# Local attention layers: where the output and value groups stand in the plan of slots

**Profiler page.** The page is one execution under the profiler, slowest core; times in us unless marked ns, Lnnn a source line. Parts: engine busy times, 40 slices in busy tenths (PEclk is TensorE's granted clock), DMA queues, the critical chain, the costliest instruction groups (busy, mean ns, idle before and its releaser), DMA issues.

```text
span 2220.3 us, 30970 instructions; the slowest of 8 cores (2213.7 to 2220.3 us)
## 1 busy us (share of the span) xinstructions
PE 1958.1 (88%) x10248; PEld 785.0 (35%) x10248; DVE 939.5 (42%) x1373; ACT 992.3 (45%) x1307; POOL 677.6 (31%) x765
## 2 busy tenths in 40 slices
PE   5899999989877777799999999788878999999994
PEld 3233333323322222344444444233223443444341
DVE  3555555545566666434112211345662431133113
ACT  0666666765466756443111111466664331222122
POOL 3344443331376656300000001475661010001101
PEclk9999999989988898899999999899999999999997
DMA  8041010120421010244444445300003465456842
GB/s 125 15 124 20 11 20 10 39 39 10 105 76 58 1 58 1 48 67 76 79 67 77 77 79 102 65 17 11 20 1 50 74 109 106 71 108 125 129 72 89
DMA packets 42874, 134.96 MB, mean 61 GB/s; under 512 B 5856, under 2 KB 10080, under 8 KB 40928
## 3 DMA queue, kind: packets, MB, share of 16 engines
q0 software_dynamic: 28496, 98.68, 27.0%
q1 hardware_dynamic: 14224, 34.30, 4.7%
HBM read 206.46 MB, written 16.78 MB: 101 GB/s over the span
## 4 chain that ended last, share of the span: by engine, by line
PE 73%; DVE 7%; issue 7%; DMA 5%; ACT 5%; POOL 2%; DVEq 0%; ACTq 0%; POOLq 0%; SPq 0%
PE PS L853 14%; PE PS L839 13%; PE PS L840 13%; PE PS L748 5%; PE PS L705 5%; PE PS L647 4%; PE PS L683 3%; PE PS L653 2%; PE PS L767 2%; DMA POOL<-w1P 2%; PE PS L754 2%; PE PS L813 2%; PE PS L660 1%; DVE PS L1037 1%; DMA HF<-xT 1%
## 5 line engine op out<-in xcount | busy, mean ns | idle before, releaser
L839 PE MATMUL PS<-HF,POOL 128*128 128x512 bf16 (+1 forms) x1408 | 534.6, 380 | 14.0 <-DMA POOL<-w1P 9.8
L840 PE MATMUL PS<-HF,POOL 128*128 128x512 bf16 (+1 forms) x1408 | 533.9, 379 | 0.0
L853 PE MATMUL PS<-POOL 128*128 128x512 bf16 (+1 forms) x1408 | 319.2, 381 | 3.9 <-DMA POOL<-w2P 3.7
L1181 DVE SCALAR_TENSOR_TENSOR POOL<-PS,SMALL,POOL 128x512 bf16<-128x512 f32 (+1 forms) x176 | 132.1, 751 | 449.2 <-ACT POOL L1416 449.0
L1416 ACT ACTIVATE POOL<-PS,SMALL 128x512 f32<-128x512 f32 (+1 forms) x176 | 121.2, 689 | 430.5 <-PE PS L840 430.4
L1243 ACT ACTIVATE SQT<-PS,DS 128x1024 bf16<-128x1024 f32 (+1 forms) x231 | 251.9, 1122 | 92.8 <-DVE PS L935 51.3
L1651 POOL DMA_DIRECT2D POOL<-w1P x88 | 46.9, 533 | 592.3 <-PE PS L840 555.6
L839 PEld LDWEIGHTS PS<-HF,POOL 128*128 128x128 bf16 (+1 forms) x1408 | 136.7, 97 | 188.4 <-issue 22.9
L853 PEld LDWEIGHTS PS<-POOL 128*128 128x128 bf16 (+1 forms) x1408 | 132.6, 98 | 191.3 <-issue 48.8
L840 PEld LDWEIGHTS PS<-HF,POOL 128*128 128x128 bf16 (+1 forms) x1408 | 137.4, 98 | 165.7 <-issue 1.2
L1619 POOL TENSOR_TENSOR SQT<-SQT,SMB 128x256 bf16<-128x256 bf16 (+1 forms) x144 | 143.7, 1000 | 126.1 <-ACT SQT L1291 125.8
(11 more groups left out here) (161 smaller groups left out, 2611.1 us busy)
## 6 DMA issues: line engine op xcount, KB each, us to landing
POOL<-w1P POOLq DMA_DIRECT2D x88, 512.0 KB, 5.1
POOL<-w2P POOLq DMA_DIRECT2D x32, 704.0 KB, 6.4
XT<-xT SPq DMA_DIRECT2D x4, 2048.0 KB, 11.7
POOL<-CSH SPq DMA_DIRECT2D x16, 512.0 KB, 3.7
x1spill<-XT SPq DMA_DIRECT2D x4, 2048.0 KB, 9.7
XT<-x1spill POOLq DMA_DIRECT2D x16, 512.0 KB, 10.4
outT<-XT SPq DMA_DIRECT2D x8, 1024.0 KB, 4.7
POOL<-wqkD POOLq DMA_DIRECT2D x8, 512.0 KB, 5.2
```

The source lines that it names most:

```text
L839: e.matmul(a[0:aw], w[:, c, 0, 0:aw], rhs, start=c == 0, stop=c == 7)
L840: mm = e.matmul(g[0:aw], w[:, c, 1, 0:aw], rhs, start=c == 0, stop=c == 7)
L853: mm = e.matmul(y, w[0:kw, kk, :], k.MC[0:kw, kk, 512 * half:512 * half + 512], start=kk == 0, stop=kk == NK - 1)
L1181: e.scalar_tensor_tensor(k.MC[0:aw, kk, 512 * half:512 * half + 512], ffn_bank(k, th, i, 0)[0:aw], lnp(k, l, "b1a")[0:aw, kk:kk + 1], gelu ...
```

**Timings so far.**

- time, median of 3: 2220.1 us (2217.98 to 2225.07)
- the profiled execution's own time: 2221.86 us
- its span, slowest core: 2220.3 us
- PE busy: 1958.1 us (88%)
- DVE, ACT, POOL busy: 939.5 (42%), 992.3 (45%), 677.6 us (31%)
- L813, context of the local layers, share of the chain that ended last: 1%
- PE busy in 570 to 720, 720 to 870, 1480 to 1630 us: 112.70, 112.05, 120.82 of 150 us each
- granted clock in the same three stretches: 0.91, 0.89, 0.94

**Reference program.**

```python
# layer 0 (dense): causal attention, 16 heads of 64, then layernorm(x + attn(x))
# then two local layers (HEADS = 8, DIM_HEAD = 64, WINDOW = 512), l = 0, 1:
def _layer(x, wqkv, qs, ksc, wo, lg, lb, w1, b1, w2, b2):
    h = shift_token(x)
    q, k, v = jnp.split(h @ wqkv, 3, axis=-1)          # then to heads
    q = l2norm(q) * qs
    k = l2norm(k) * ksc
    q, k = rotary_xpos(q, k)
    o = local_attention(q, k, v)     # each block of 512 sees itself and the 512 tokens behind
    x = x + o @ wo
    h = shift_token(x)
    h = (h - mu) / jnp.sqrt(var + 1e-05) * lg + lb
    a, g = jnp.split(h @ w1 + b1, 2, axis=-1)
    return x + (a * gelu(g)) @ w2 + b2
# at the end layernorm(x + layers(x))
```

**Patch.**

```diff
     fill = [(n, LGroup("v", b, i)) for b, slots in
-            enumerate(((-6, -5, -4, -3), (6, 7, 8, 9), (27, 28, 29, 30), (45, 46, 47, 48)))
+            enumerate(((-6, -5, -4, -3), (9, 9, 10, 10), (28, 28, 29, 30), (48, 48, 49, 50)))
             for i, n in enumerate(slots)]
-    fill += [(20 * b - 1 + d, LGroup("o", b - 1, d)) for b in (1, 2, 3) for d in range(8)]
+    fill += [(20 * b - 2 + n, LGroup("o", b - 1, d)) for b in (1, 2, 3)
+             for d, n in enumerate((0, 0, 1, 2, 5, 5, 6, 7))]
     for norm in soft_norms(l):
         fill += [(norm.sums, LGroup("sm", norm.t, norm.tag)), (norm.sums + 1, LGroup("sq", norm.t, norm.tag))]
     for n, g in fill:
-        plan[n].insert(1, g)
+        plan[n].append(g)
```

**After the run.** New time over old: 1.0095, so slower.

| | before | after |
|---|---|---|
| time, median | 2219.84 us (4 runs, 2217.98 to 2225.07) | 2242.58 us (4 runs, 2239.62 to 2245.55) |
| ratio to before | | 1.0095, 95% interval 1.008 to 1.0111 |
| span of the slowest core | 2220.3 us | 2244.0 us |
| profiled execution's own time | 2221.86 us | 2245.55 us |

The kernel is slower by 22.7 us; every core's span is longer (2213.7 to 2220.3 before, 2226.9 to 2244.0 after). The changed file has one line more, so L1041 before is L1042 after, L760 is L761, and L767 is L768.

A forecast was written before the change was run, and what follows sets the result against it. TensorE was taken to carry the local layers' time, with waits in rotation slots. Gains of 10 us (23 emptied slots) and 3 us (10 kept fillers), less about 1 us, made 12 us: 2208 us, 8 in 10 between 2189 and 2228.

The forecast's parts named there:

- the change removes it: Local layers: rotation and sum of squares take different banks, ending TensorE's 34.4 us wait for VectorE's steps on the rotation.
- What the wait was worth: Sum of squares behind a mid-slot filler: 34.4 us in 23 cases, 1.5 us each, all on TensorE's path.
- mostly finds it over: In 10 slots keeping their filler, now last, the next group meets the wait later; some 3 us gained in all.
- The exchange over 23 emptied slots: Slots losing their filler: 5.01 us become 2.82 + 1.75 = 4.57 us, gaining 0.44 us each, 10 us over 23.
- the price of the moved work: A value group moved to another slot costs about 1.75 us of its 1.90 us there, as matmuls overlap at edges.
- The emptied slot: A rotation slot without its filler: bound by ScalarE, 2.82 us, against 5.01 us with a value group in it.
- the strongest way to a slower time: Emptied slots leave gaps that lower the clock: exchange gain nil, 2236 us; slower by over 0.3% had chance 0.20.
- some ten falls: Clock falls after gaps in emptied slots, at 1.5 to 2 us each, in the slower case of 2236 us.
- the reason given for holding back the gain: Emptied slots are bound by ScalarE; in layer 0 TensorE waits 34.2 us in 22 cases for exponentials before scores.

**Why the prediction was wrong.**

- **The outcome.** 2208 us was forecast, in 2189 to 2228 us, and faster the likeliest; 2242.6 us was measured. The main cause: the wait that the change was to remove passed to the fillers and the next rotations, which stand in slots where nothing covers it, and the work taken out of 23 slots ran at the lower clock where it was put. In the local layers the same matmuls took 489.3 instead of 472.6 us, and idle time grew from 155.6 to 162.6 us: 23.6 us in all.
- **The step that failed first: "the change removes it".** It was right that rotation and sum of squares would take different banks. The sum of squares had waited 34.4 us for VectorE's two steps on the rotation and afterwards didn't wait for them at all. But with two banks in strict turn, whichever group comes third waits for the rotation's bank. The fillers' waits for it rose from 5.6 to 39.9 us, those of later rotations from 11.0 to 17.8 us. All waits of TensorE for this step together went from 58.4 to 65.6 us.
- **What the wait was worth was read from its end alone.** A filler between rotation and sum of squares ran for 1.0 to 1.9 us while VectorE worked, time that no row of waits lists. With the filler last that cover is gone. With every filler last in its old slot, and nothing else changed, the kernel took 2253.2 us (1.0154), and the waits of sum of squares and fillers for that step rose from 40.0 to 63.4 us. The prediction gave the slots that keep their filler (10 by its count, 9 by the plan) a gain of 3 us, as the next group "mostly finds it over". It did not: five of these slots took 34.3 us in place of 20.6, and together they cost 12 us, as putting those fillers back in the middle showed (2228.8 us, 1.004).
- **The exchange over 23 emptied slots, forecast as a gain of 10 us, was a loss of 9 us, and the term that was too small is the price of the moved work.** The emptied slot was priced about right: 2.82 us in place of 5.01 was forecast, and 2.96 in place of 4.96 us is their mean, 46 us gained in all. For the moved work the sum had 1.75 us, 23 times, at the full clock: 40 us. The slots that got it (32 groups, since 7 came from other slots) took 69.3 us more, 2.2 us a group, though 18 of the groups are outputs of only 4 matmuls and the 1.75 us was that of a value group of 8. At the full clock the 32 would have added some 43 us (an estimate). The rest is the lower clock, at which 45.7 us of their busy time ran instead of 4.8 us, and 9.7 us of waits. With the new slots but the old order in the other rotation slots, idle time in the local layers stayed at 154.8 us and TensorE's busy time rose by 11.9 us.
- **The clock was named as the strongest way to a slower time, with 2236 us, and given too little weight.** That it was at work is shown by filling the gaps: 92 repeated matmuls in the emptied slots took the changed kernel from 2242.6 to 2233.5 us, and its busy time at the 0.5 clock from 139 to 105 us. The same repeats in the kernel before, where those slots were full, made it 25 us slower. The prediction priced the clock at some ten falls of 1.5 to 2 us, 15 to 20 us; there were five more falls (28 instead of 23), and the 34 us more of busy time at half speed are worth some 17 us, an estimate. So this size was about right, and the sum of the forecast had nothing for it. But the way as named, emptied slots alone, gave 9 us and not the 16 us that 2236 us meant; the rest came from the fillers put last.
- **What the clock did.** The granted clock has two levels in these traces, 0.5 and 1.0 (1.2 and 2.4 GHz). In layer 0 of the changed kernel it fell at 771.0 us, after 1.5 us of matmuls and a wait of 2.57 us, and again at 794.9 us, after a wait of 1.59 us, 0.4 us of matmuls and into a wait of 2.35 us. The Trainium skill, "TensorE: Matmul & The Clock Gate", section "A second HAM failure mode: psum-queue depth-cycling", tells of the same: small idle times between groups that cycle through PSUM banks make the clock swing between its two levels, and the loss is in throughput. This case's traces agree: the mean clock of the local layers went from 0.88 and 0.91 to 0.84 and 0.87, and with the new slots alone busy time grew while idle time stayed.
- **ScalarE, the reason given for holding back the gain, was not it.** TensorE's waits for exponentials before its scores fell, in layer 0 from 34.2 to 29.3 us.

The split of the 22.7 us into 12 us (fillers last) and 9 us (new slots) is measured, within about 5 us. In the mean of the 8 cores the new slots added 9.5 us of busy time and no idle time to the local layers, the fillers last 9.1 us of idle and 3.5 us of busy time. How far a gap caused the fall behind it, and the fall the next gap, isn't settled.

**What to carry to other kernels.**

When groups take two buffers in strict turn, a slow reader holds up the group two places on, whichever it is: changing the order picks who waits. Put the independent work between the slow group and the next user of its buffer (ahead of the slow group it was as good here, ratio 0.9989), and before moving such work price the time that it hides as well as the wait that is left. Where TensorE already has gaps, work taken out of one slot can run at the lower clock in the slot that gets it, even if the sum of idle time stays: price it there, and look at the granted clock of the stretch beside the busy time.

**What was not expected of the hardware.**

- Added matmuls made a kernel faster: 92 more, and 7 to 9 us less, as the granted clock in layer 1 rose from 0.87 to 0.92 (span of the attention there 307.6 to 297.4 us).
- Fillers first and fillers in the middle take the same time within 0.3% (ratio 0.9989), though the waits of sum of squares and fillers have other names: 40.0 us for VectorE's step on the rotation with the filler in the middle, against 11.3 us for it plus 30.0 us for the fillers' own readers with the filler first.
